# A decoder layer on one core: transposes of the identity before six waits of TensorE's opening turn

### What does this kernel compute?

```python
# 16 heads of slot attention over all 1024 tokens' projections
x = x + slot_attention(layernorm(x), Wq, Wk, Wv, Wg, Wo, Ws1, Ws2, bs2, g_norm_weight)
# 32 heads of 8, rotary positions, keys and values from ctx (128 wide)
x = x + cross_attention(layernorm(x), ctx, pos, Wq, Wkv, Wout, bout)

def ffn(x):                        # 8 experts of 128, the best 2 of each token, and a shared one
    scores = sigmoid(xt @ gate_w.T)
    top_scores, sel = top_k(scores, 2)
    h = silu(routed_x @ w1[e].T) * (routed_x @ w3[e].T)      # for each expert e
    out_r = out_r + h @ w2[e].T * m
    shared = silu(xt @ sw1.T) * (xt @ sw3.T) @ sw2.T
x = x + ffn(layernorm(x))
```

### Which lines change?

Ahead of six steps of the opening turns TensorE transposes the identity, `ident` into the first 128 columns of the bank that the step will write: after the wait for the bank, before the wait for the step's inputs. The counts are 15, 2, 4, 26, 6 and 5, 58 in all. The step then overwrites what it needs of the bank. ("T", 0, 0) is the third step of the turn after the opening one. Nothing reads the transposed identity.

```diff
@@ -1131,6 +1131,7 @@
 X_SP_END = [("QT", 0, 7), ("ST", 0, 5), ("ST", 0, 6), ("ST", 0, 7)]
 AHEAD = {"L1": 1, "TT": 1, "QT": 1, "L2": 0, "AV": 0, "AC": 0, "AB": 0, "DV": 0, "AT": 0, "OUT": 0, "S3": 0, "HN": 0,
     "HT": 0, "GT": 0, "R": 0, "U": -1, "T": -1, "Y": -1, "ST": -1}
+KEEP_CLOCKED = {("G", 2, 2): 15, ("AT", 0, 0): 2, ("OUT", 0, 0): 4, ("HT", 0, 0): 26, ("GT", 0, 0): 6, ("T", 0, 0): 5}
 FILLERS = ("G", "L1", "TT", "L2", "AB", "AT", "OUT", "HT", "GT", "U", "T", "6QK", "6VG", "6ST", "6SN", "6CS")
@@ -1367,6 +1368,9 @@
                     for part in parts_of(step, n):
                         wait_bank(pe, step, part, b)
                     ps = filled(step, parts_of(step, n)[0], b)
+
+                    for _ in range(KEEP_CLOCKED.get((step, n, b), 0)):
+                        pe.transpose(ps[:, 0:TOK], ident, ident)
                 if step in LAST_TWO:
```

### What did one profiled run look like?

One profiled execution on the slowest core, in us unless ns is written; L12 is line 12 of the kernel. 1 busy time (PEld: TensorE's weight loads), 2 busy tenths in 40 slices (PEclk: granted clock), 3 DMA queues, 4 the chain that ended last, 5 costly groups with the idle time before them and its releaser, 6 DMA issues. The chain is left out here.

```text
span 604.4 us, 13988 instructions
## 1 busy us (share of the span) xinstructions
PE 573.9 (95%) x4346; PEld 483.0 (80%) x4346; DVE 489.6 (81%) x1150; ACT 353.6 (59%) x1136; POOL 285.4 (47%) x324
## 2 busy tenths in 40 slices
PE   5989999999999999999999999988699999999997
PEld 5868888888888888888888888976467777777786
DVE  6999978977977977986987987785878878878775
ACT  4438566657557556656556676745645565565552
POOL 3366854745754663664665656755832212211000
PEclk9999999999999999999999999998869999999999
DMA  8200100100100200200200000244101021011000
GB/s 276 71 0 16 75 1 35 54 2 34 53 0 0 87 0 0 87 0 0 87 0 0 18 3 1 89 153 163 37 10 55 18 65 46 19 63 48 2 10 20
DMA packets 17009, 25.64 MB, mean 42 GB/s; under 512 B 2880, under 2 KB 12608, under 8 KB 16832
## 3 DMA queue, kind: packets, MB, share of 16 engines
q1 hardware_dynamic: 16960, 25.03, 12.2%
HBM read 17.55 MB, written 1.05 MB: 31 GB/s over the span
## 5 line engine op out<-in xcount | busy, mean ns | idle before, releaser
L947 POOL TENSOR_TENSOR sa_qt<-sa_rope_cos,sa_rope_sin 128x512 f32<-128x512 f32 x32 | 41.2, 1286 | 45.8 <-DVE sa_rope_sin L798 42.5
L884 ACT ACTIVATE sa_v<-bank 128x256 f32<-128x256 f32 x64 | 24.5, 382 | 61.8 <-PE bank L268 61.7
L857 ACT ACTIVATE sa_ex<-sa_okb,sa_minus_top 128x64 f32<-128x64 f32 x128 | 42.9, 339 | 24.9 <-DVE sa_minus_top L750 24.8
L266 PE MATMUL bank<-ht_hi,sa_qk_hi 128*128 128x512 f32 x128 | 55.2, 431 | 1.3 <-DVE sa_gate L803 0.9
L947 POOL TENSOR_TENSOR sa_kt<-sa_rope_cos,sa_rope_sin 128x512 f32<-128x512 f32 x32 | 41.2, 1287 | 27.9 <-DVE sa_rope_sin L798 27.9
L266 PE MATMUL bank<-sa_vg_hi,ht_hi 128*128 128x512 f32 x128 | 53.0, 414 | 0.5 <-DVE sa_rope_sin L798 0.5
L1532 DVE TENSOR_REDUCE xf_neg_top<-bank 128x4 f32<-128x512 f32 x64 | 40.8, 680 | 14.2 <-PE bank L1410 14.2
L267 PE MATMUL bank<-sa_vg_lo,ht_hi 128*128 128x512 f32 x128 | 50.5, 395 | 0.0
L268 PE MATMUL bank<-sa_vg_hi,ht_lo 128*128 128x512 f32 x128 | 50.5, 395 | 0.0
L268 PE MATMUL bank<-ht_hi,sa_qk_lo 128*128 128x512 f32 x128 | 50.5, 394 | 0.0
L267 PE MATMUL bank<-ht_lo,sa_qk_hi 128*128 128x512 f32 x128 | 50.2, 392 | 0.0
(11 more groups left out here) (206 smaller groups left out, 1825.4 us busy)
## 6 DMA issues: line engine op xcount, KB each, us to landing
sa_qk_raw<-in_wqk SPq DMA_DIRECT2D x8, 512.0 KB, 3.6
sa_vg_raw<-in_wvg SPq DMA_DIRECT2D x8, 512.0 KB, 3.2
sa_wo_raw<-in_wo SPq DMA_DIRECT2D x8, 256.0 KB, 3.0
xf_kt<-xf_rot_hi SPq DMA_DIRECT2D x16, 128.0 KB, 2.1
xf_qt<-xf_rot_hi SPq DMA_DIRECT2D x16, 128.0 KB, 2.1
xf_w_raw<-in_w SPq DMA_DIRECT2D x2, 640.0 KB, 6.5
xf_w_raw<-in_w SPq DMA_DIRECT2D x1, 1152.0 KB, 8.0
xs<-in_x SPq DMA_DIRECT2D x2, 512.0 KB, 4.6
```

What stands on the lines that cost most here:

```text
L266: pe.matmul(out, w_hi, m_hi, start=first, stop=False)
L857: ins = act.activation(ex[:, s, u, :], okb[:, s, u, :], ACT.Exp, bias=minus_top[:, s, u:u + 1], accum_out=total[:, buffer_of(i, g, 4), u:u ...
L947: pool.tensor_tensor(dst[:, h, c * HALF:(c + 1) * HALF], rope_cos[:, s, :], rope_sin[:, s, :], ALU.add).then_inc(roped, 1)
```

### How long did it take before?

| | us |
|---|---|
| median of 3 executions | 605.26 (605.17 to 606.41) |
| the profiled execution | 606.2, span 604.4 |
| TensorE busy in the span | 573.9 (95%) |
| VectorE busy | 489.6 (81%) |
| ScalarE busy | 353.6 (59%) |
| GpSimd busy | 285.4 (47%) |
| mean granted TensorE clock | 0.983 |

### What was predicted before the run?

TensorE was taken to bound the kernel through most of the span (95% busy). 3.5 + 0.7 - 0.55 + 0.3, about 4 us off 605.26, gave 601.4 us, range 599.0 to 605.8.

### Faster or slower?

Run time stayed within half a per cent, down by 0.29%.

| | before | with the change |
|---|---|---|
| median, us | 605.81 (20 executions) | 604.00 (20 executions) |
| ratio | | 0.9971, 95% interval 0.9958 to 0.9983 |
| the profiled execution: time, span, us | 606.2, 604.4 | 602.71, 600.9 |
| its mean granted clock | 0.983 | 1.000 |

The change is faster by 0.29%, 1.8 us, where about 4 us were forecast. The time lies inside the range, the gain is less than half of the forecast one. The profiled execution gained 3.5 us of span, almost the forecast; the median did not.

The account below looks back on a forecast made before the run.

Parts of the forecast that it names:

- the size of the saving behind the wait before hid: TensorE's work from 440 to 450 us: a held clock saves 4.5 us, of which 3.5 us was counted.
- 0.3 us: Last term of the sum, added as a gain of 0.3 us with no place in the kernel named.
- 0.7 for the gate product: Gate product in the opening turn: 0.7 us more gained, given as an estimate.
- 0.55 for the five: Before the next turn's first T: five transposes cannot fill the wait for hid and put 0.55 us behind it.
- The 26 transposes before hn: Before hn's transposes: 26 at about 0.11 us each fit the 3.28 us TensorE stands idle, perhaps holding the clock.
- The 15: Before the rotated keys' transposes: end at 419.0, not before 418.27, 0.8 us late, about repaid by a held clock.
- The rival: Before T: about 2 us idle, clock falls anyway, 0.8 + 0.55 us remain, 606.6 us; slower by over 0.2% 0.12.

### Why the prediction had the direction right and the size wrong

**The main cause.** The change gains time that TensorE spent at half clock before. In the two profiled executions all of it is there at the product with xf_wq, at 450.74 us before and 447.11 us with the change, 3.63 us earlier; from there to the end both took 153.7 to 153.8 us. Of the 3.63 us, 2.45 are made from the transposes of xf_h (the normed row of sequence 3) on, where TensorE has hardly a wait left: that stretch took 8.03 us before, mostly at a clock of 0.50, and 5.58 us at the full clock. The other 1.18 us are made ahead of xf_h, where the restored clock gives less, as TensorE then waits for VectorE. The median gains 1.8 us and not 4. In 21 of 30 executions of the change the mean clock was 0.997 and not 1.000; the one of them with a trace had one fall left, behind xf_h, and 7.07 us for the stretch. Their median was 603.92 us, that of the six with a clock of 1.000 602.68 us. And the kernel before took 605.81 us at its median, 0.4 less than in its profiled execution.

**The failed step is the size of the saving behind the wait before hid.** The prediction put 3.5 us on the low clock of 440 to 450 us. From the transpose of hid (439.80 us before) to the product with xf_wq the time went from 10.94 to 8.47 us: 2.47 us in the execution whose clock held, and 0.97 us (9.97 us left) in the one with a residual fall, the common kind. The waits that took the rest, 1.21 us before xf_h and 0.52 before the next logits, are VectorE's. With ten more transposes before xf_h nine of twelve executions had a clock of 0.999 or 1.000 (six of 30 without), so that wait has a part in the residual fall; the time, 603.02 us, could not be told from the change's 603.52.

**That the sum is near the profiled pair is in part luck.** It added 0.3 us, of which the prediction does not say where it comes from, 0.7 for the gate product and 3.5, and took off 0.55 for the five. The pair has 0.55 up to hn, 1.12 and 2.47, and 0.51 off. One term too large by 1.0 us met others too small by 0.7.

**One trace stood for all executions.** The profiled execution of the kernel before took 606.2 us at a clock of 0.983. Over 79 undisturbed executions on three chips its median was 605.45 us, and its fastest, at 0.991, took 602.61: as fast as the change's fastest, 602.50. The time went with the clock: a median of 602.85 us in the seven executions at 0.991, 605.78 in the 19 at 0.983, 606.96 in the 16 at 0.980. The change does not lower the best time, it makes good executions commoner. A forecast from the pair of traces, 3.5 us of span, is right for the pair and double the difference of the medians.

**The 26 transposes before hn fit the wait, but were not needed for the gain.** They took 3.00 us and left a wait of 0.36, as worked out. The prediction hung the gain on them. With the 26 alone the kernel took 605.54 us, ratio 1.0006 (0.9988 to 1.0025); with all but the 26 it took 603.59 us, ratio 0.9975 (0.9957 to 0.9993), the same as the whole change. What they give is small: from the transposes of hn to VectorE's operation for xf_h it took 9.43 to 9.46 us in the three traces whose clock was low over hn's transposes and the gate product, and 8.83 to 8.86 us in the seven others, 0.6 us less. A fall a little later did not even cost that: with the clock at 0.50 from 435 to 440 us it took 8.83 us, and TensorE still waited 0.38 us for xf_h. With only the 6 before the gate product and the 5 before hid the kernel took 603.01 us; without these two groups 604.13 us, ratio 0.9984 (0.9961 to 1.0006). This points to the late groups and does not settle it, as the intervals of the two overlap, and no kernel was run with added transposes that leave the clock as it was.

**The 0.7 us for the gate product was 1.12 us and then partly lost.** hid was ready 1.67 us earlier (its operation started at 437.63 us, not 439.30), 0.55 of it gained before hn. The routing on VectorE runs beside GpSimd's splitting of the weights in both kernels, and the steps that are long beside it changed: from hid's operation to xf_h's it took 2.82 us before and 3.36 us with the change, so that only 1.13 us were left at xf_h.

**The 0.55 us charged to the five was spent and given back.** They start only behind hid, as read from the banks (at 438.04 us), and put about 0.5 us before the transpose of hid. But TensorE waits again before xf_h: without the five that wait is 1.63 us, with them 1.22, and from hid's operation to the transposes of xf_h it is 3.89 and 3.90 us. Leaving them out made the kernel 0.8 us slower on the same chip (604.30 against 603.52), with intervals that overlap.

**The 15 were late by as much as worked out.** Two executions without a fall at this place compare it: in one of the change the keys' transposes started at 419.02 us and hn's at 431.99, in the one with the 26 alone at 418.25 and 431.33, 0.77 and 0.66 us earlier. In the kernel before, with its fall at 418 us, hn's started at 432.69: against that trace the 15 are repaid, with 0.55 us over. Without them the kernel took 604.02 us, inside the noise of the change's 603.52, so for the medians that is not shown.

**The rival did happen in part.** It had the clock fall again, behind an idle of about 2 us before hid, and 606.6 us. The idle was 1.09 us and the fall came later, behind the next wait; it cost 1.2 us between the medians of the executions with and without it, and did not eat the gain. Where the idle before the five was 2.01 us, the clock fell in one trace, of the kernel without the 26, and not in another, of the kernel with only the 6 and the 5; the two kernels took 603.59 and 603.01 us.

The same work got its falls at different places. The change had one from 443 to 447 us in one execution and none in another. The idle of 1.93 us at 418 us brought a fall in the kernel before (0.80 from 420 to 425 us) and none in the version with the 26 alone (1.00), which is the same up to there. The Trainium skill, in TensorE: Matmul & The Clock Gate, section What's actually happening, says that the activity watch runs freely and does not restart with the kernel. By that the same program meets it at another phase each time; the falls at 418 and 443 us, there in one execution and not in another, agree, but no run here shows the phase itself.

### What carries over to other kernels?

Before counting a low clock as recoverable, ask stretch by stretch whether TensorE has waits behind it. A low clock ahead of a wait for another engine is free only if that engine does not wait for the slowed work: low from 434 to 441 us it cost nothing, low from 432 us, over hn's transposes and the gate product that VectorE's routing waits for, it cost 0.6 us at xf_h. So the mean clock says little across kernels: without the 26 it was 0.992 and the median 603.59 us, with them 0.997 and 603.52. Work added to hold a clock should be judged over many executions with the clock of each beside its time, since one trace shows one placement of the falls. And where such work can't start before the data it means to bridge, it may still be free, if the next wait takes it up.

### What was not expected of the hardware?

- The same kernel, with no edit, gave clocks of 0.977 to 0.991 and times of 602.6 to 609.2 us before the change; the change gave 0.993 to 1.000 and 602.5 to 605.7 us.
- Two VectorE operations on 128x8 took 0.90 and 0.65 us beside GpSimd's 128x512 and 128x256 subtractions, and 0.17 us each when they came after them. In the change both ended within 0.03 us of a GpSimd operation (440.39 and 440.36 us, 441.07 and 441.04). That VectorE is held up by the other engine is read from the traces and was not tried.
- In one trace an idle of 3.28 us followed by six added transposes had the full clock back by 435 us; in that of the kernel before, without them, it stayed at half up to 449 us, with TensorE busy 9.73 of the last 10 us.
